# Causal attention's division by the softmax sums moved from VectorE in the attention to GpSimd in the projection

### What does this kernel compute?

```python
NUM_HEADS, HEAD_DIM = 16, 32                      # x: (4, 1024, 512) float32
scores = jnp.einsum('bhqd,bhkd->bhqk', q, k) * (1.0 / np.sqrt(hd)) + bias[None]   # half the heads forward, half backward
attn = jax.nn.softmax(scores, axis=-1)
out = jnp.einsum('bhqk,bhkd->bhqd', attn, v)
out = out.transpose(0, 2, 1, 3).reshape(B, S, D)
return out @ Wf + bf
...
x = _layernorm(x + _L0_attn_ref(x, ...), axis=-1)
x = _layernorm(x + _L0_xattn_ref(x, ctx_1024, ctx_1024, mask_Bx1xSxS2_ik1), axis=-1)
x = _layernorm(x + _L0_ffn_ref(x, ...), axis=-1)
```

### Which lines change?

In causal attention VectorE no longer multiplies: the sum of the two parts and the reciprocal are written side by side, 33 columns to a head, and stored so (rows of 528 instead of 512 floats). GpSimd multiplies each tile of 128 tokens in the projection, before it is turned; for the first group it does so at the end of its work in the attention. The buffers of the exponentials are packed closer (1152 instead of 2048 columns). TensorE's turning waits for GpSimd's four products of a group rather than for the load; the next load waits for these products rather than for the turning.

```diff
+def divided_rows(nc, out, given):
+    by_head = given.rearrange("p (h w) -> p h w", w=OW)
+    return nc.gpsimd.tensor_tensor(out.rearrange("p (h e) -> p h e", e=HD), by_head[:, :, 0:HD],
+                                   by_head[:, :, HD:OW].to_broadcast([P, H, HD]), ALU.mult)
...
+    def scale_rows(self, nc, pool):
+        pool.wait_ge(self.rows_in, 16)
+        for tt in range(TG):
+            divided_rows(nc, self.scaled[:, tt, :], self.rows[:, tt, :]).then_inc(self.rows_scaled, 1)
...
-        PW = PAIR * S
+        PW = (ST + 1) * P if causal else PAIR * S
...
-            return u // PAIR % NPP, 0 if u % PAIR == 0 else S
+            return u // PAIR % NPP, 0 if u % PAIR == 0 else width(u - 1)
...
-                    sp.wait_ge(o_scaled, i * HB + HB + 1)
+                    sp.wait_ge(o_recip if causal else o_scaled, i * HB + HB + 1)
...
-                        nc.vector.tensor_tensor(osum[n % 2][:, qs, :], ob[j][:, :, HD + 1:VW], oraw[n % 2][:, qs, 0:HD],
+                        out = ost[:, qs, m * OW:m * OW + HD] if causal else osum[n % 2][:, qs, :]
+                        nc.vector.tensor_tensor(out, ob[j][:, :, HD + 1:VW], oraw[n % 2][:, qs, 0:HD],
                                                 ALU.add).then_inc(o_read, 1)
...
-                    nc.vector.tensor_tensor(ost[:, :, m * HD:(m + 1) * HD], osum[n % 2][:],
-                                            rden[n % 2][:].unsqueeze(2).to_broadcast([P, ST, HD]), ALU.mult).then_inc(o_scaled, 1)
+                    out = ost[:, :, m * OW + HD] if causal else rden[n % 2][:]
+                    nc.vector.reciprocal(out, oraw[n % 2][:, :, HD]).then_inc(o_recip, 1)
...
                 steps(pool, prologue, step, None if causal else add_row)
+                if following is not None:
+                    following.scale_rows(nc, pool)
...
-                        sp.wait_ge(tr.turned, g * KT + KT)
+                        sp.wait_ge(scaled, g * TG + TG)
                         sp.dma_start(at[v][:], token_group(attn, g + 2)).then_inc(a_in[v], 16)
...
                 pool.wait_ge(b_in, 16)
-                with pool.Fori(0, NG // 2) as i:
-                    for v in range(2):
-                        pool.wait_ge(x_in[v], i * 16 + 16)
-                        for tt in range(TG):
-                            nc.gpsimd.tensor_tensor(xs[v][:, tt, :], xs[v][:, tt, :], bfb[:], ALU.add).then_inc(biased, 1)
+                add_bias(0)
+                divide(1)
+                for g in range(1, NG):
+                    if g + 1 < NG:
+                        divide(g + 1)
+                    add_bias(g)
...
                     if g + 1 < NG:
                         if tt == 0:
-                            pe.wait_ge(a_in[1 - v], (g + 1) // 2 * 16 + 16)
-                        tr.turn(nc, pe, g * KT + KT + tt, tt, at[1 - v])
+                            pe.wait_ge(scaled, (g + 2) * TG)
+                        tr.turn(nc, pe, g * KT + KT + tt, tt, an[1 - v])
```

More of the change, by code:

```diff
@@ L576 @@
 PAIR = 2
+OW = HD + 1
+def divided_rows(nc, out, given):
+    by_head = given.rearrange("p (h w) -> p h w", w=OW)
+    return nc.gpsimd.tensor_tensor(out.rearrange("p (h e) -> p h e", e=HD), by_head[:, :, 0:HD],
+                                   by_head[:, :, HD:OW].to_broadcast([P, H, HD]), ALU.mult)
 class ProjectionInputs:
@@ L585, in __init__ @@
         self.wh, self.wl = kit.sb("wfh", [P, KT, D], F16), kit.sb("wfl", [P, KT, D], F16)
-        self.rows, self.bias = kit.sb("at0", [P, TG, D], F32), kit.sb("bf_all", [P, D], F32)
+        self.rows, self.bias = kit.sb("at0", [P, TG, H * OW], F32), kit.sb("bf_all", [P, D], F32)
+        self.scaled, self.rows_scaled = kit.sb("an0", [P, TG, D], F32), kit.sem("p_rows_scaled")
         self.w_in, self.wsplit, self.rows_in, self.b_in = (kit.sem(n) for n in ("pw_in", "pw_split", "pa_in0", "pb_in"))
@@ L638, in attention_phase @@
         oraw = [sb(f"oraw{j}", [P, ST, HD + 1], F32) for j in range(2)]
-        osum = [sb(f"osum{j}", [P, ST, HD], F32) for j in range(2)]
-        rden = [sb(f"rden{j}", [P, ST], F32) for j in range(2)]
-        ost = sb("ost", [P, ST, HB * HD], F32)
+        osum = [sb(f"osum{j}", [P, ST, HD], F32) for j in range(0 if causal else 2)]
+        rden = [sb(f"rden{j}", [P, ST], F32) for j in range(0 if causal else 2)]
+        OC = OW if causal else HD
+        ost = sb("ost", [P, ST, HB * OC], F32)
         sc = [kit.ps(f"{name}_sc{j}", [P, S]) for j in range(2)]
@@ L846, in store @@
                 def store(i):
-                    sp.wait_ge(o_scaled, i * HB + HB + 1)
-                    columns = ds(i % (H // HB) * (HB * HD), HB * HD)
+                    sp.wait_ge(o_recip if causal else o_scaled, i * HB + HB + 1)
+                    columns = ds(i % (H // HB) * (HB * OC), HB * OC)
                     if causal:
@@ L1186, in step @@
                         act.wait_ge(pv_done, i * (HB * UH) + t + 1 + PRIME)
-                        act.wait_ge(o_scaled, head)
+                        if causal:
+                            act.wait_ge(o_read, head * 2)
+                            act.wait_ge(o_recip, head)
+                        else:
+                            act.wait_ge(o_scaled, head)
                         for j in range(2):
@@ L1201, in _ @@
                 dve.sem_inc(pv_done, PRIME)
-                dve.sem_inc(o_scaled, 1)
+                dve.sem_inc(o_recip if causal else o_scaled, 1)
                 dve.sem_inc(o_read, 2)
@@ L1264, in gather @@
                 def gather(i, n):
-                    head = i * HB + n
-                    dve.wait_ge(o_scaled, head)
+                    head, m = i * HB + n, n % HB
+                    if not causal:
+                        dve.wait_ge(o_scaled, head)
+                    elif m == 0:
+                        dve.wait_ge(o_out, i * 16)
                     for j in range(2):
@@ L1270, in gather @@
                         dve.wait_ge(o_half, head * 2 + j + 1)
-                        nc.vector.tensor_tensor(osum[n % 2][:, qs, :], ob[j][:, :, HD + 1:VW], oraw[n % 2][:, qs, 0:HD],
+                        out = ost[:, qs, m * OW:m * OW + HD] if causal else osum[n % 2][:, qs, :]
+                        nc.vector.tensor_tensor(out, ob[j][:, :, HD + 1:VW], oraw[n % 2][:, qs, 0:HD],
                                                 ALU.add).then_inc(o_read, 1)
                 def scale(i, n):
[L1276 to L1283, removed]
-                    nc.vector.tensor_tensor(ost[:, :, m * HD:(m + 1) * HD], osum[n % 2][:],
-                                            rden[n % 2][:].unsqueeze(2).to_broadcast([P, ST, HD]), ALU.mult).then_inc(o_scaled, 1)
+                    m = n % HB
+                    out = ost[:, :, m * OW + HD] if causal else rden[n % 2][:]
+                    nc.vector.reciprocal(out, oraw[n % 2][:, :, HD]).then_inc(o_recip, 1)
                 def prologue():
@@ L1427, in projection_phase @@
         eps = kit.sb("p_eps", [P, 1], F32)
-        at = [given.rows, kit.sb("at1", [P, TG, D], F32)]
+        at = [given.rows, kit.sb("at1", [P, TG, H * OW], F32)]
+        an, scaled = [given.scaled, kit.sb("an1", [P, TG, D], F32)], given.rows_scaled
         xs = [kit.sb(f"px{v}", [P, TG, D], F32) for v in range(2)]
@@ L1483, in _, with divide, add_bias @@
             def _(pool):
-                pool.wait_ge(b_in, 16)
-                with pool.Fori(0, NG // 2) as i:
-                    for v in range(2):
-                        pool.wait_ge(x_in[v], i * 16 + 16)
-                        for tt in range(TG):
-                            nc.gpsimd.tensor_tensor(xs[v][:, tt, :], xs[v][:, tt, :], bfb[:], ALU.add).then_inc(biased, 1)
+                def divide(g):
+                    pool.wait_ge(a_in[g % 2], 16 * (g // 2 + 1))
+                    if g >= 2:
+                        pool.wait_ge(tr.turned, (g - 1) * KT)
+                    for tt in range(TG):
+                        divided_rows(nc, an[g % 2][:, tt, :], at[g % 2][:, tt, :]).then_inc(scaled, 1)
+                def add_bias(g):
+                    pool.wait_ge(x_in[g % 2], 16 * (g // 2 + 1))
+                    for tt in range(TG):
+                        nc.gpsimd.tensor_tensor(xs[g % 2][:, tt, :], xs[g % 2][:, tt, :], bfb[:], ALU.add).then_inc(biased, 1)
+                pool.wait_ge(b_in, 16)
+                add_bias(0)
[4 more added lines that the diff above has]
+                    add_bias(g)
             @block.tensor
             def _(pe):
-                pe.wait_ge(a_in[0], 16)
+                pe.wait_ge(scaled, TG)
                 for d in range(KT):
-                    tr.turn(nc, pe, d, d, at[0])
+                    tr.turn(nc, pe, d, d, an[0])
                 pe.wait_ge(wsplit, 2)
@@ L2376, in decoder_layer @@
     place_dram = scratch("scr_place", [H, S], F16)
-    attn, x1_dram = (scratch(n, [T, D], F32) for n in ("scr_attn", "scr_x1"))
```

(1 more changed line is left out.)

### Where does the old version spend its time?

One profiled execution on the slowest core, in us unless ns is written; L12 is line 12 of the kernel. 1 busy time (PEld: TensorE's weight loads), 2 busy tenths in 40 slices (PEclk: granted clock), 3 DMA queues, 4 the chain that ended last, 5 costly groups with the idle time before them and its releaser, 6 DMA issues. The chain is left out here.

```text
span 3026.1 us, 77400 instructions
## 1 busy us (share of the span) xinstructions
PE 2630.5 (87%) x24211; PEld 1421.5 (47%) x24211; DVE 2272.2 (75%) x4433; ACT 1873.4 (62%) x3765; POOL 1815.4 (60%) x1206
## 2 busy tenths in 40 slices
PE   7999788888887969999999999993999999704999
PEld 4555345555554534555555555551444444301444
DVE  8888767777776777888888888875434467798776
ACT  3444377777776536777777777774333577696333
POOL 3444489999998318999999999995000244300000
PEclk9999999999999989999999999996999999856999
DMA  8999734444444761122233233225534688897432
GB/s 304 335 330 329 237 97 132 129 137 126 131 135 129 253 230 45 52 83 89 79 111 95 79 111 95 79 61 173 184 151 166 214 266 288 284 405 283 134 109 83
DMA packets 327409, 511.13 MB, mean 169 GB/s; under 512 B 40108, under 2 KB 160940, under 8 KB 327288
## 3 DMA queue, kind: packets, MB, share of 16 engines
q1 hardware_dynamic: 323816, 502.94, 49.8%
q0 software_dynamic: 1952, 6.29, 0.6%
q10 hardware_dynamic: 1520, 0.43, 0.1%
HBM read 262.27 MB, written 194.28 MB: 151 GB/s over the span
## 5 line engine op out<-in xcount | busy, mean ns | idle before, releaser
L1360 POOL TENSOR_TENSOR cross_plo<-cross_p 128x2048 f16<-128x2048 f32 (+1 forms) x256 | 859.7, 3388 | 45.2 <-ACT cross_p L1134 45.2
L1248 DVE CUSTOM_DVE_ANT_0 cross_junk<-cross_sc,rows 128x1024 bf16<-128x1024 f32 x512 | 618.0, 1222 | 108.2 <-PE cross_sc L990 98.9
L1134 ACT ACTIVATE cross_p<-cross_st 128x512 f32<-128x512 f32 x1024 | 556.2, 595 | 209.5 <-PE cross_st L1037 209.5
L1360 POOL TENSOR_TENSOR self_plo<-self_p 128x1024 f16<-128x1024 f32 (+7 forms) x512 | 578.1, 1164 | 12.2 <-ACT self_p L1134 11.9
L1134 ACT ACTIVATE self_p<-self_st,self_strip 128x512 f32<-128x512 f32 (+3 forms) x768 | 415.1, 582 | 137.3 <-PE self_st L1035 108.2
L1248 DVE CUSTOM_DVE_ANT_0 self_junk<-self_sc,self_strip 128x1024 bf16<-128x1024 f32 (+7 forms) x512 | 371.2, 753 | 130.0 <-PE self_sc L996 129.4
L1032 PE MATMUL cross_st<-cross_qa,cross_ka 97*128 97x512 f16 x1024 | 395.7, 386 | 2.4 <-ACT cross_p L1134 1.0
L1037 PE MATMUL cross_st<-rows,idbig 128*128 128x512 f16 x1024 | 391.1, 382 | 0.0
L1061 PEld LDWEIGHTS cross_o<-cross_vh,cross_p 128*128 128x128 bf16 x4096 | 270.0, 97 | 77.3 <-issue 22.4
L1061 PE MATMUL cross_o<-cross_vh,cross_p 128*128 128x65 f16 x4096 | 297.4, 191 | 6.0 <-POOL cross_plo L1360 5.6
L1982 POOL TENSOR_SCALAR v_w<-v_w 128x512 f32<-128x512 f32 x96 | 60.1, 626 | 396.1 <-ACT v_w L1959 396.0
(11 more groups left out here) (277 smaller groups left out, 5889.7 us busy)
## 6 DMA issues: line engine op xcount, KB each, us to landing
self_strip<-self_strips SPq DMA_DIRECT2D x60, 516.0 KB, 3.1
scr_gate<-gt_y SPq DMA_DIRECT2D x96, 256.0 KB, 2.1
v_w<-scr_gate SPq DMA_DIRECT2D x96, 256.0 KB, 4.1
scr_h<-v_w SPq DMA_DIRECT2D x96, 256.0 KB, 4.1
scr_up<-v_y SPq DMA_DIRECT2D x48, 256.0 KB, 4.3
wu_hi<-scr_h SPq DMA_DIRECT2D x24, 512.0 KB, 9.5
wu_lo<-scr_h SPq DMA_DIRECT2D x24, 512.0 KB, 10.5
j_u<-scr_up SPq DMA_DIRECT2D x24, 512.0 KB
```

The lines of the kernel that those rows point to most:

```text
L1134: nc.scalar.activation(p32[j][:, b + q0 - a:b + q1 - a], stp[cc % 2][:, 0:q1 - q0], ACT.Exp, bias=bias, scale=SM).then_inc(expd, 1)
L1248: nc.vector.tensor_tensor_reduce(junk[slot % 2][:, 0:w], sc[slot % 2][:, 0:w], bias, 1.0, -3e38, ALU.add, ALU.max, qmax[n % 2][:, qt:qt + ...
L1360: nc.gpsimd.tensor_tensor(plo[j][:, a:z], p32[j][:, a:z], high, ALU.subtract).then_inc(lo_g, 1)
```

### How long did it take before?

| | us |
|---|---|
| time, median of 3 runs (3028.1 to 3029.84) | 3028.96 |
| span of the profiled execution | 3026.1 |
| GpSimd busy of 80 us, 640 to 720 us (causal attention) | 80.00 |
| TensorE, VectorE, ScalarE busy in the same 80 us | 67.16, 61.61, 60.77 |
| VectorE's scaling L1284, 64 times: first and last start | 405.9, 972.0 |
| TensorE busy of 40 us, 1040 to 1080 us (projection) | 35.36 |
| GpSimd, VectorE busy in the same 40 us | 9.90, 32.13 |

### Did it help?

The kernel needs nearly the same time, 0.14% more.

| | before | after |
|---|---|---|
| median of 20 runs each, us (lowest to highest) | 3029.28 (3025.77 to 3033.13) | 3034.04 (3027.83 to 3039.86) |
| span of the profiled execution | 3026.1 | 3033.2 |
| GpSimd's last low half ends | 970.3 | 965.0 |
| SyncE's first load of the projection | 977.2 | 973.0 |
| VectorE adds the first tile (L1577, now L1613) | 987.4 | 980.8 |

The kernel became slower: ratio 1.0014, 95% interval 1.0008 to 1.0020, or about 4 us of 3030. The table splits the difference of the two traces, one execution each, by stage: the projection begins 4.2 us earlier and ends 6.8 us later, so it takes 151.1 us instead of 140.1. From there on the two traces differ little (7.1 us at the end of the span).

The account below looks back on a forecast made before the run. The prediction took GpSimd to set the pace in causal attention, the other engines having slack. Its terms, -10 - 0.4 + 0.5 + 5.5, gave about -4 us, so 3025 us, range 3016 to 3034.

Parts of the forecast that it names:

- the attention's gain: Causal attention: one VectorE scaling per head falls away, 64 x 0.166, about 10 us gained.
- the price of this wait: Projection start: second group's products stand behind bias additions, so TensorE stalls once, 5 to 6 us, counted as 5.5.
- GpSimd sets the pace of the attention: Causal attention: GpSimd's low halves have no idle time; VectorE's multiplication matters only through GpSimd, 166 ns per 1024-wide low half.
- The first group's products cost 0 to 1 us: End of attention: four products of about 1.3 us each follow GpSimd's last low half; counted at 0.5 us.
- the last store starts 0.4 us earlier: End of attention: the store of the last rows starts about 0.4 us earlier, counted as gain.
- Later groups: Projection after the second group: some 10.5 us of GpSimd work in about 16 us, so nothing counted.
- The slower end: Projection: loads wait behind an earlier group's norm, turning waits 2 us in six groups, about 3037 us; chance of slower 0.15.

Follow-up runs that it names:

- the attention's part alone: The changed kernel without GpSimd's products in the projection, rows turned unscaled as loaded, division left out; 3023.52 us, 0.9978 of the kernel before.

### Why was the prediction wrong?

The prediction was a small gain, 3025 us; the kernel took 3034 us, just above the range's upper end, and lost about 4 us. The main cause of the loss is a wait that the prediction named and sized too small: TensorE stands idle for 6.9 us at the start of the projection, until GpSimd has scaled the second group, because these products queue behind 4.93 us of bias additions. With that one wait taken away the kernel took 3027.9 us, 0.9992 of before, against 1.0014 with it, so it costs about 7 us. With the products put ahead of the bias additions it took 3028.8 us. Two terms of the sum failed, both in size: the attention's gain, counted at 10 us, of which the traces show 4 to 6, and the price of this wait, counted at 5.5 us.

- *GpSimd sets the pace of the attention, and VectorE's multiplication holds it up by 166 ns a head: right.* Without the multiplication the 1024-wide low half took 1893 to 1895 ns instead of 2060; with the multiplication put back in the attention it took 2052. Three heads of the trace before (643 to 663 us) show where the two meet: the multiplication starts while the 512-wide low half runs and ends about 0.3 us into the 1024-wide one behind it (652.88 to 653.57 us in one of them, whose 1024-wide low half starts at 653.29). The Trainium skill, "SBUF — State Buffer", section "Who interferes with whom", states that a VectorE instruction with two SBUF inputs contends with a GpSimd instruction that reads SBUF; the trace agrees, with 160 ns between the kernels with and without the multiplication.
- *So the attention gains 10 us: too much. This is the term that was off most.* From the first low half to the end of the last the kernel before took 582.3 us, the six traces without the multiplication 576.0 to 578.1, and the one with it put back 582.0: a gain of 4 to 6 us. The sum took GpSimd's shorter work in full as time saved. In the first trace of the change the low halves' busy time fell by 8.9 us, but GpSimd's idle time rose by 3.6: 0.8 in the wait for the first low half, 0.9 in later waits for ScalarE's exponentials (4.8 us instead of 3.9), and the rest stays open. In whole time the attention's part alone gave 0.9978, a gain of 3 to 10 us by its interval.
- *The first group's products cost 0 to 1 us, and the last store starts 0.4 us earlier: neither can be told from the spread.* Between GpSimd's last low half and the projection's first load lay 8.0 us instead of 6.9, but 7.3 and 8.4 in the two other traces without these products, and 7.5 to 8.3 in the others with them. The four products took 6.08 us there, against 4.04 us for four in the projection.
- *One stall of 5 to 6 us at the second group: right in place and cause, too small.* The products took 1.04 us each, less than the 1.3 assumed, but TensorE came to the wait sooner: its first tile was out 7.8 us after the projection's first load, against 10.2 before, when it ran that tile largely at half its clock (granted clock 0.50 from 981 to 984 us, 0.56 from 984 to 987). And in both traces of the change the granted clock fell to 0.50 within the wait and stayed low behind it: from the turning behind the wait to the next turning went 4.4 and 6.0 us, then 3.0 in both, so some 1.4 and 3.0 us came on top of the idle time. The projection took 151.1 and 149.1 us in these traces, and 141.8 in the trace with this one wait gone.
- *Later groups: nothing counted, and no run shows that to be wrong.* The traces of the change show no wait of TensorE for products there. With nobody waiting for the products the kernel still took 0.9985, against 0.9978 without products; with only the second group's wait gone, 0.9992: two steps of some 2 us each, neither of which its interval sets apart from nothing. In the first trace of the change the granted clock fell twice more in the later groups (0.62 at 1017 to 1020 us, 0.50 at 1083 to 1086), in the second not at all, in the kernel without products once (0.50 at 1011 to 1014), and with nobody waiting twice (0.57 at 1011 to 1014, 0.52 at 1029 to 1032); so the clock is no settled cause of these steps, and they stay open. The slower end that the prediction named, 2 us of waiting in each of six later groups and 3037 us, did not happen; that the measured time came near it is chance.

By ratios, on 3030 us: the attention's part -7, the products without waits +2, the later waits +2, the second group's wait +7, together +4. These are steps from one ratio to the next, so they add up to the measured one by themselves; only the first and the last are clear of their intervals.

### What carries over to other kernels?

When work moves to an engine that is idle on average, look at where it lands in that engine's queue at the start of the stage: here 4.93 us of other work stood ahead of the new work, and it became a stall of 6.9 us, as TensorE's next tiles stood behind that wait in its own queue (placing the wait later in that queue was not tried). Put what the critical engine waits for ahead of what has accumulators or buffers to hide behind; here two exchanged lines on GpSimd, and two in the order of the loads, made most of the loss good. And when the pacing engine gets less work, do not count all of it as time saved: here 8.9 us less shortened its stretch by 6.0 us.

### What did the runs show of the hardware that was not expected?

A GpSimd product of 128x512 with a broadcast factor took 1.04 us, and the addition of two whole 128x512 tiles in the same stage 1.27 us. But beside VectorE's 2.65 us subtraction of the projection's weights, which reads two SBUF operands, one of the first group's four products took 3.09 us, some 2 us longer than its neighbours:

```profile
L585 POOL TENSOR_TENSOR an<-at x4: 1035/1037/3087, 965.0 to 970.0; 128x512 f32<-128x512 f32 x4
```

```profile
966.49 2.65 DVE L620 SCALAR_TENSOR_TENSOR wfl<-wf,wfh 128x2048 f16<-128x2048 f32 x1
```

The first row gives the shortest, median and longest product in ns. The long one begins at 966.96 us, within the subtraction. The four products took 6.08 us in all five traces that have them there; no run took the subtraction away.
